# Cross-attention in a Perceiver block: score steps in pairs, other first loads, and the second half's sums gathered on VectorE

**Trace summary.** One profiled execution on the slowest core, in us unless ns is written; L12 is line 12 of the kernel. 1 busy time (PEld: TensorE's weight loads), 2 busy tenths in 40 slices (PEclk: granted clock), 3 DMA queues, 4 the chain that ended last, 5 costly groups with the idle time before them and its releaser, 6 DMA issues.

```text
span 98.9 us, 2206 instructions; the slowest of 8 cores (95.2 to 98.9 us)
## 1 busy us (share of the span) xinstructions
PE 87.0 (88%) x904; PEld 59.0 (60%) x904; DVE 51.3 (52%) x110; ACT 38.8 (39%) x89; POOL 30.6 (31%) x50
## 2 busy tenths in 40 slices
PE   5955799998879999999999969995998999899980
PEld 2333498676677887778778748671545363535520
DVE  0442962799975676305299799007360237124820
ACT  0525923563222244575446444420653164214210
POOL 6000002029970000966729807450020060003000
PEclk9999855799999999999999999999999999999999
DMA  1969999998400000000000000000000000000001
GB/s 37 235 207 332 284 314 214 278 287 282 172 7 0 0 0 0 7 0 7 0 0 7 3 3 10 0 0 0 7 0 0 0 0 0 0 7 0 0 0 27
DMA packets 3114, 6.74 MB, mean 68 GB/s; under 512 B 344, under 2 KB 1824, under 8 KB 2976
## 3 DMA queue, kind: packets, MB, share of 16 engines
q1 hardware_dynamic: 2736, 6.20, 21.8%
q10 hardware_dynamic: 368, 0.40, 1.7%
HBM read 6.53 MB, written 0.07 MB: 67 GB/s over the span
## 4 chain that ended last, share of the span: by engine, by line
PE 65%; DVE 18%; DMA 7%; ACT 4%; issue 2%; SPq 1%; DVEq 0%
PE banks L515 8%; PE banks L529 8%; DMA raw<-ctx_dram 7%; PE banks L418 7%; PE banks L432 7%; DVE maxima L896 6%; PE banks L511 5%; PE banks L376 4%; PE banks L703 4%; PE banks L545 3%; PE banks L686 2%; PE banks L675 2%; DVE k_lo L881 2%; PE banks L393 2%; PE banks L471 2%
## 5 line engine op out<-in xcount | busy, mean ns | idle before, releaser
L356 POOL TENSOR_TENSOR p_sum<-probs 128x256 f32<-128x256 f32 x24 | 17.5, 751 | 19.1 <-ACT probs L786 13.0
L786 ACT ACTIVATE probs<-banks 128x512 f32<-128x512 f32 (+1 forms) x28 | 14.3, 564 | 13.1 <-PE banks L515 13.1
L896 DVE TENSOR_REDUCE maxima<-banks 128x4 f32<-128x1792 f32 (+3 forms) x9 | 14.8, 1639 | 7.7 <-PE banks L483 5.0
L376 PE MATMUL banks<-ident_b 128*128 128x512 bf16 x41 | 11.7, 381 | 0.0
L529 PE MATMUL banks<-probs,v 128*32 128x128 f32 (+1 forms) x208 | 8.6, 279 | 0.0
L432 PE MATMUL banks<-wv_hi,ctx_hi 128*128 128x256 f32 (+1 forms) x26 | 7.9, 303 | 0.0
L753 ACT ACTIVATE v<-banks 128x512 f32<-128x512 f32 (+1 forms) x7 | 4.0, 566 | 9.8 <-PE banks L432 9.8
L432 PE MATMUL banks<-wv_lo,ctx_hi 128*128 128x256 f32 (+1 forms) x26 | 7.3, 282 | 0.0
L515 PE MATMUL banks<-qb_hi,k_hi 64*128 64x256 f32 (+1 forms) x52 | 7.3, 277 | 0.0
L515 PE MATMUL banks<-qb_hi,k_lo 64*128 64x256 f32 (+1 forms) x52 | 7.3, 276 | 0.0
L418 PE MATMUL banks<-ctx_hi,wk_hi 128*128 128x448 f32 (+2 forms) x16 | 5.5, 433 | 2.0 <-ACT ctx_hi L736 2.0
(11 more groups left out here) (175 smaller groups left out, 155.9 us busy)
## 6 DMA issues: line engine op xcount, KB each, us to landing
ew<-expert_w_dram SPq DMA_DIRECT2D x1, 2048.0 KB, 16.7
raw<-ctx_dram SPq DMA_DIRECT2D x2, 448.0 KB, 8.1
raw<-ctx_dram SPq DMA_DIRECT2D x1, 450.0 KB, 9.8
lqkv<-l_wqkv_dram SPq DMA_DIRECT2D x1, 384.0 KB, 10.8
wk<-wk_dram SPq DMA_DIRECT2D x1, 256.0 KB, 3.1
raw<-ctx_dram SPq DMA_DIRECT2D x1, 256.0 KB, 4.6
wq<-wq_dram ACTq DMA_DIRECT2D x1, 256.0 KB, 8.5
wv<-wv_dram SPq DMA_DIRECT2D x1, 256.0 KB, 10.3
```

What stands on the lines that cost most here:

```text
L356: pool.tensor_tensor(p_sum[n // 2 % PS][w][:], at[:, 0], at[:, 1], ALU.add).then_inc(psum_ready, 1)
L376: pe.matmul(idle, what[:], what[:].unsqueeze(1).to_broadcast([P, 4, P]), start=True, stop=True)
L786: act.activation(probs[s % PR][w][0:r, 0:n].rearrange("p t m -> p (t m)"), s_banks(s)[w][0:r, 0:n * 2 * P], ACT.Exp, scale=DH ** -0.5).the ...
L896: dve.tensor_reduce(out, src[:, :, 0:at.stop - at.start], AX.X, ALU.max).then_inc(m_taken, 1)
```

**Old kernel.**

- median of 3: 99.98 us
- profiled execution: time, span of its slowest core (6): 100.68 us, 98.9 us
- spans of the eight cores: 95.2 to 98.9 us
- busy: TensorE, VectorE, ScalarE, GpSimd: 88%, 52%, 39%, 31%
- the chain that ended last: TensorE, VectorE, DMA: 65%, 18%, 7%
- first scores of step 1 start, last weighing ends, on core 6: 38.84 us, 66.8 us
- prepare_out on VectorE: 49.14 to 55.3 us
- finish_sums(0) on VectorE: 55.79 to 57.67 us
- a centring of latent weights: reduce, scale, subtract: 57.58 to 59.19 us
- one maxima reduction of 128x1792: 2.03 us
- GpSimd's adds of 128x256 (24): 17.5 us, 751 ns each

**Computes.**

```python
# x (8, 64, 256), ctx (8, 1601, 256); 16 heads of 16
x = x + xattn(layernorm(x), ctx, ctx)      # the change acts here
x = x + attn(layernorm(x))                 # a global latent and a local attention layer
x = x + ffn(layernorm(x))                  # 8 experts, top 1

def xattn(q, k, v):
    qh, kh, vh = heads(q @ Wq + bq), heads(k @ Wk + bk), heads(v @ Wv + bv)
    scores = einsum('bhsd,bhtd->bhst', qh, kh) / sqrt(16)
    attn = softmax(scores)                 # over the 1601 context rows
    return merge(einsum('bhst,bhtd->bhsd', attn, vh)) @ Wo + bo
```

**Modification.** Four things are changed. (1) First loads: ScalarE loads its function table ahead of its DMA issues; wq is loaded by SyncE behind context chunk 1; chunk 1 is split before the normalisation of x; the FRONT list turns x one K item later, q likewise, and takes maxima later among the V items; three warm matmuls follow ("K", 1, 0). (2) Scores are issued in pairs, and the weighings and adds of two steps follow together. (3) combine_up moves from step 8 to behind the first weighing, in a bank of its own. (4) In the second half steps 7 to 11 are gathered on VectorE into p_all, which TensorE adds up once; step 12 is added directly from probs (both tiles), and GpSimd adds only the first half's steps.

```diff
+def added(s):
+    return len(tiles(STEPS[s][1])) == 2 and s < NK
+def gathered(s):
+    return NK <= s < NS - 2
...
-FRONT = [("K", 0, 0), ("K", 1, 0), ("X",), ("K", 0, 1), ("Q",), ("K", 1, 1), ("K", 0, 2), ("M", 0, 0), ("K", 1, 2), ("K", 0, 3),
-         ("M", 0, 1), ("K", 1, 3), ("V", 0), ("M", 0, 2), ("V", 1), ("V", 2), ("M", 0, 3), ("V", 3), ("V", 4), ("V", 5),
-         ("SHIFT", 0), ("V", 6), ("M", 1, 0), ("V", 7), ("V", 8), ("M", 1, 1), ("V", 9), ("V", 10), ("V", 11),
+FRONT = [("K", 0, 0), ("K", 1, 0), ("K", 0, 1), ("X",), ("K", 1, 1), ("Q",), ("K", 0, 2), ("K", 1, 2), ("M", 0, 0),
+         ("K", 0, 3), ("M", 0, 1), ("K", 1, 3), ("V", 0), ("V", 1), ("M", 0, 2), ("V", 2), ("V", 3), ("V", 4), ("M", 0, 3),
+         ("V", 5), ("V", 6), ("V", 7), ("SHIFT", 0), ("V", 8), ("M", 1, 0), ("V", 9), ("M", 1, 1), ("V", 10), ("V", 11),
          ("M", 1, 2), ("V", 12)]
...
             load_context(0)
             load_context(1)
+            sp.dma_start(flat(wq), io["wq"]).then_inc(wq_loaded, 16)
             load_context(2)
...
             def add_up(s):
...
+                if gathered(s):
+                    if gathered(s + 1):
+                        return
+                    pe.wait_ge(gather_done, s - NK + 1)
+                    src = [p_all[p // 2][:] for p in range(PAIRS)]
+                elif added(s):
+                    pe.wait_ge(psum_ready, 2 * s + 2)
+                    src = [p_sum[s % PS][p // 2][:] for p in range(PAIRS)]
                 else:
                     pe.wait_ge(p_ready, 2 * s + 2)
...
+                    if item == ("K", 1, 0):
+                        keep_clock(3, what=warm)
...
+            for b, batch in enumerate(BATCHES):
+                for item in batch:
                     if item[0] == "S":
                         score(item[1])
...
+                if b:
+                    weigh(2 * b - 1)
+                weigh(2 * b)
+                for s in (2 * b - 3, 2 * b - 2):
+                    if s >= 0:
+                        add_up(s)
+                if b == 0:
                     combine_up()
-                elif s == 10:
+                elif b == 6:
                     project_bias()
                     project_out(0)
             for s in range(NS - 3, NS):
...
+            act.preload_act_table_set("natural_log_exp_and_others")
             act.dma_start(x_in[0:NQ, :], io["x"]).then_inc(x_loaded, 16)
             act.dma_start(const[:, 0:C_ROPE], io["table"]).then_inc(const_loaded, 16)
-            act.dma_start(wq[:].rearrange("p c n -> p (c n)"), io["wq"]).then_inc(wq_loaded, 16)
-            act.preload_act_table_set("natural_log_exp_and_others")
...
             split_hi(0)
+            split_hi(1)
             act.wait_ge(const_loaded, 16)
             act.wait_ge(mv_ready, 1)
             inv_sqrt(x_scale[:], x_log[:], mv[0:NQ, 0, 1:2], x_scaled, 1.0, eps(0, NQ))
-            split_hi(1)
...
+            def gather(s):
+
+                dve.wait_ge(p_ready, 2 * s + 2)
+                at = probs[s % PR]
+                if s == NK:
+                    dve.tensor_tensor(p_all[0][:], at[0][:, 0], at[0][:, 1], ALU.add)
+                    dve.tensor_tensor(p_all[1][:], at[1][:, 0], at[1][:, 1], ALU.add).then_inc(gather_done, 1)
+                else:
+                    dve.wait_ge(gather_done, s - NK)
+                    dve.tensor_tensor(p_all[0][:], p_all[0][:], at[0][:, 0], ALU.add)
+                    link(dve.tensor_tensor(p_all[1][:], p_all[1][:], at[1][:, 0], ALU.add))
+                    dve.tensor_tensor(p_all[0][:], p_all[0][:], at[0][:, 1], ALU.add)
+                    dve.tensor_tensor(p_all[1][:], p_all[1][:], at[1][:, 1], ALU.add).then_inc(gather_done, 1)
...
             prepare_out()
+            gather(NK)
+            gather(NK + 1)
             finish_sums(0)
+            gather(NK + 2)
             dve.wait_ge(wol_loaded, 16 * 2)
             centre(wo_lat[0], wo_mean[:, 2:4], 2)
-            dve.wait_ge(comb_full, 1)
-            for c in range(DC):
...
+            gather(NK + 3)
             centre(wo_lat[1], wo_mean[:, 4:6], 2)
+            gather(NK + 4)
             finish_sums(1)
```

More of the change, by code:

```diff
@@ L144, in perceiver @@
         p_sum = [[sb(f"p_sum{i}{w}", [P, 2 * P]) for w in range(2)] for i in range(PS)]
+        p_all = [sb(f"p_all{w}", [P, 2 * P]) for w in range(2)]
         o_sum, o_rec, o_all, o_n = (sb(n, [P, DC, NQ]) for n in ("o_sum", "o_rec", "o_all", "o_n"))
@@ L199, in perceiver @@
         o_ps = bank[6:8]
-        out_ps = comb_ps = bank[6]
+        out_ps, comb_ps = bank[6], bank[7]
         x_loaded, x_again_loaded, const_loaded, late_loaded = (
@@ L226, in perceiver @@
         psum_ready, sums_done, o_full = sem("psum_ready"), sem("sums_done"), sem("o_full")
+        gather_done = sem("gather_done")
         o_ready, out_full = sem("o_ready"), sem("out_full")
@@ L349, in _ @@
             for s, (c, k) in enumerate(STEPS):
-                if len(tiles(k)) == 2:
+                if added(s):
                     for w in range(2):
@@ L490, in turn_maxima @@
                     banks_taken(("SHIFT", 0))
+                else:
+                    pe.wait_ge(comb_taken, DC)
                 pe.wait_ge(negmax_ready, c + 1)
@@ L535, in add_up @@
                 c, k = STEPS[s]
[L536 to L540, removed]
+                if gathered(s):
[6 more added lines that the diff above has]
+                    src = [p_sum[s % PS][p // 2][:] for p in range(PAIRS)]
                 else:
                     pe.wait_ge(p_ready, 2 * s + 2)
[L543 to L547, removed]
+                    src = [probs[s % PR][p // 2][:, j] for j in range(len(tiles(k))) for p in range(PAIRS)]
+                r = rows(tiles(k)[0])
+                for i, part in enumerate(src):
+                    p = i % PAIRS
+                    ins = pe.matmul(o_ps[c][32 * p:32 * p + 32, P:2 * P], ones_f[0:r], part[0:r, p % 2 * P:(p % 2 + 1) * P],
+                                    start=False, stop=(k == NK - 1), skip_group_check=True)
+                if added(s):
+                    ins.then_inc(sums_done, 1)
+                elif k == NK - 1:
+                    ins.then_inc(o_full, 1)
             def project_bias():
                 pe.wait_ge(bias_ready, 1)
-                pe.wait_ge(comb_taken, DC)
+                pe.wait_ge(o_ready, 1)
                 for i, part in enumerate((bv_wo_hi, bv_wo_lo)):
@@ L565, in combine_up @@
                 pe.wait_ge(up_loaded, 16)
-                pe.wait_ge(o_ready, 1)
+                pe.wait_ge(v_ready, NK)
                 for c in range(DC):
@@ L584, in _ @@
                     turn_maxima(0)
[L585 to L590, removed]
+            for b, batch in enumerate(BATCHES):
+                for item in batch:
                     if item[0] == "S":
                         score(item[1])
-                        return
                     elif item[0] == "R":
@@ L763, in _ @@
                     keep_k_hi(*item[1:])
-                    if item == ("K", 1, 0):
+                    if item == ("K", 0, 1):
                         split_hi(2)
@@ L780, in _ @@
                     act.wait_ge(pv_done, s - PR + 1)
-                    if len(tiles(STEPS[s - PR][1])) == 2:
-                        act.wait_ge(psum_ready, 2 * (s - PR - (s - PR > NK - 1)) + 2)
+                    if added(s - PR):
+                        act.wait_ge(psum_ready, 2 * (s - PR) + 2)
+                    elif gathered(s - PR):
+                        act.wait_ge(gather_done, s - PR - NK + 1)
                     else:
@@ L921, in finish_sums, with keep_combined @@
                 dve.tensor_tensor(o_n[:, c], o_all[:, c], o_rec[:, c], ALU.mult).then_inc(o_ready, 1)
+            def gather(s):
[4 more added lines that the diff above has]
+                    dve.tensor_tensor(p_all[1][:], at[1][:, 0], at[1][:, 1], ALU.add).then_inc(gather_done, 1)
+                else:
+                    dve.wait_ge(gather_done, s - NK)
[3 more added lines that the diff above has]
+                    dve.tensor_tensor(p_all[1][:], p_all[1][:], at[1][:, 1], ALU.add).then_inc(gather_done, 1)
+            def keep_combined():
+                dve.wait_ge(comb_full, 1)
+                for c in range(DC):
+                    dve.tensor_scalar(w_lat[0][:, c, :, QH:QKV],
+                                      comb_ps[:, c * P:(c + 1) * P].rearrange("p (h n) -> p h n", h=2),
+                                      norm[:, 0, c:c + 1], None, ALU.mult).then_inc(comb_taken, 1)
             def prepare_out():
@@ L953, in _ @@
                     dve.tensor_copy(xn_t[:].rearrange("p c q -> p (c q)"), turn_x_ps[:, 0:DC * NQ]).then_inc(xt_ready, 1)
+                elif item[0] == "Q":
                     split_lo(2)
-                elif item[0] == "Q":
                     split_q()
-                    split_lo(3)
                 elif item[0] == "K":
                     if item == ("K", 0, 0):
```

(16 more changed lines are left out.)

**After the run.** Run time went up by 2.3%.

The changed kernel takes 102.21 us (median of 4, 101.89 to 102.52) where the kernel before takes 100.08 us (median of 4, 99.95 to 100.77). Some executions on this chip fall into a slower state, as one of the four after (101.94 us) did, so the ratio, 1.0233 with a 95% interval of 1.015 to 1.0316, is of the others alone. The kernel is slower by some 2 us. The forecast was 97.2 us.

A forecast was written before the change was run, and what follows sets the result against it. The projections and the score steps were taken to bound the end: 99.98 - 3.0 - 0.2 = 96.8 us, stated as 97.2 us because the slowest of eight cores counts and one may keep a low stretch; range 95.0 to 99.4 us.

The forecast's parts named there:

- take 1.2 us: Score steps, after TensorE's wait for VectorE: remaining sums and last weighing take 1.2 us, ending the half near 66.5 us.
- a side way: Strongest way to slower: long wait halves the tail's clock, one core loses its early clock; 102.0 us; slower by over 1%: 0.09.
- 3.0 us for the projections: Projections: core 6 loses 3.3 us to half clock; after VectorE's maxima take part back, the gain counted is 3.0 us.
- x was to load 1.3 us later: First loads: x and the table load about 1.3 us later, but are used later too.
- 1.5 us for a gather: Second-half score steps: VectorE's adds of 128x256, estimated at 0.37 us each, take 1.5 us a step.
- 11 us for the queue: VectorE from step 8's probabilities: four gathers (6.0), finish_sums (1.9), two centrings (3.2), some 11 us, ending near 65.3 us.
- a wait of 2.7 us: Before the last sums: TensorE has waited about 2.7 us for VectorE when its queue ends near 65.3 us.
- the gain of 0.2 us: Score steps: the half ends near 66.5 us instead of 66.8 us, gaining about 0.2 us; the wait eats the rest.
- TensorE's 3.3 us: Score steps: TensorE alone would gain 3.3 us from paired steps, the removed combination wait and fewer adds.
- 1.5 us of switching: Score steps: pairing saves about six 0.20 us idle switches to scores and six shorter ones, 1.5 us.
- the early combination 0.96 us: Score steps: TensorE's wait of 0.96 us ahead of the combination goes.
- One add instead of five: Second-half sums on TensorE: five adds become one, the last pair is read twice; 0.8 us less.

**Why the prediction was wrong.**

**The main cause.** The change put the second half's sums into VectorE's queue, in turn with two centrings of later weights, and TensorE, done with all else, waits 3.63 us for the last of them on every core. During that wait or right behind it the granted clock falls to 0.50, which makes the rest dearer too. With the sums back on GpSimd and all else as changed, the kernel took 97.43 us; with only the two centrings moved out of the gathers' way, the sums still on VectorE, 97.32 us (before, on the same chip: 100.80 us). The changed kernel itself takes 102.21 us, beside 100.08 us before. On its slowest core the stretch from the scores of step 1 to the last weighing takes 28.4 us, and 24.8 us with GpSimd's sums; the stretch behind it 34.3 and 32.6 us.

**The step that failed: what follows the wait was priced at full clock.** The prediction let the last sums and the last weighing "take 1.2 us" and put nothing down for the part behind them. It had the wait right ahead of them and knew, from the early stretch, that gaps cost the clock; but it kept the fall as a side way and put 0.09 on a slower kernel. The fall came on all eight cores: the clock is 0.50 to 0.71 in the window from 64 to 68 us. On core 6 the last sums and the weighing took 2.3 us, and on the slowest core the part behind them took 34.3 us instead of 32.6 us. With sixteen matmuls on a constant tile put into the wait, which add nothing to the result and leave the sums as late as before, the clock stayed 1.00, the last sums and the weighing took 1.3 us, and the kernel took 99.99 us against 100.80 us before: its profiled execution was 2.3 us shorter than the changed kernel's.

So of the 4.7 us between the slowest cores of the changed kernel (100.6 us) and of the one with GpSimd's sums (95.9 us), the wait, net of the sums that TensorE saves, is 2.8 us (27.6 against 24.8 us from step 1's scores to the last weighing, both at full clock). The half clock is 2.4 us: 0.8 us in that stretch, 28.4 us against 27.6 us with the matmuls in the wait, and 1.6 us behind it. The projections give 0.5 us of it back.

The Trainium skill says of TensorE's clock, in "TensorE: Matmul & The Clock Gate", section "Part 1: The HAM clock gate", that the throttled clock is the default and activity releases it. The trace agrees: 1.00 up to the wait, 0.50 during or behind it, and 1.00 throughout where the wait is filled with matmuls.

**The second step that failed: 3.0 us for the projections.** The prediction priced the lost clock of the slowest core and took that as the gain of the kernel. The slowest core reached step 1's scores only 0.9 us sooner, the median core 0.8 us (38.1 to 37.3 us). After the change six of eight cores do keep the clock from 8 to 20 us, but cores 0 and 3 lose it from 8 us on (0.60 and 0.61 in the window from 8 to 12 us). And the new order isn't as fast at full clock: the first maxima start at 18.25 us on core 1 after, at 16.98 us on core 5 before, both at clock 1.00, and step 1's scores at 36.3 and 35.1 us. Which of the new order's parts costs this was not tested. One reading was off without a place in the sum: x was to load 1.3 us later behind the function table, but its issue starts at 0.77 us where it started at 0.74 us, beside the table load and not behind it, and on core 6 it lands 0.4 us later.

**The wait was foreseen, and sized 0.9 us too short.** The prediction counted 1.5 us for a gather, 11 us for the queue, and a wait of 2.7 us. Measured are 1.5 us, 10.8 us (52.9 to 63.7 us) and 3.63 us: by the same events TensorE came 0.7 us sooner than thought, and the last gather 0.2 us later. So the gain of 0.2 us that the prediction had left for the score steps was not there: with the clock kept, the stretch was still 0.2 us longer than before (27.6 against 27.4 us). The sum wasn't of one piece either, since TensorE's 3.3 us less a wait of 2.7 us make 0.6 us and not 0.2 us. And the last weighing before ended on core 6 at 66.7 us (66.26 us and 0.40 us long), not at 66.8 us.

The Trainium skill, "VectorE: DVE Perf Modes", section "The TRN2 errata", gives for an fp32 tensor_tensor of N columns (N + 151)/0.96 ns; for 256 columns an estimate by it is 424 ns. The trace agrees, with 0.42 us each. Two that follow without a wait start 0.34 us apart in the trace, though, and the queue goes by that.

**How the misses add up.** On the slowest core the forecast had 3.0 us less up to step 1's scores, 0.2 us less in the score steps and nothing behind them. Measured are 0.9 us less, 1.0 us more and 1.6 us more. Of these 4.9 us the half clock is 2.4 us, the projections 2.1 us, and the wait 0.4 us.

**What held.** Issuing scores in pairs was to save 1.5 us of switching, the early combination 0.96 us, together 2.5 us: with both and the sums on GpSimd the stretch from step 1's scores to the last weighing fell from 27.4 to 24.8 us, 2.6 us. The two weren't run apart, and the 0.20 us from which the 1.5 us was counted is idle time of the weight loads; the matmuls at the same place show none, so only the total is shown. One add instead of five was to save 0.8 us on TensorE: with the sums on VectorE and the centrings moved, and the 0.97 us of waiting left there taken off, the stretch would be 0.8 us shorter still. The way to slower that was named, a long wait and a half clock for the tail while a core still loses its early clock, is what core 0 shows. It was given 102.0 us; 102.21 us were measured. No sum stood behind the 102.0 us, so that it came this close is in part luck. The mechanism was named and the odds on it were wrong.

**What to carry to other kernels.**

Work that moves to an engine "with room" goes into a queue, and what counts is when its last piece leaves that queue, behind everything placed in it; put what the critical engine waits for ahead of what is needed only later. Where a forecast has TensorE idle for some microseconds, price what follows at half the clock too, or fill the wait with matmuls, and give that case a real share of the odds: here a wait of 3.63 us cost the clock on eight of eight cores, while with the centrings moved the waits of 0.97 and 1.10 us at and just behind the same place left it at 1.00. A gain read on the slowest core counts only as far as the next slowest lets it.

**What was not expected of the hardware.**

- The low clock outlasts its cause by different times on the cores of one execution: the same wait of 3.63 us was followed by a clock of 0.59 from 64 to 68 us and 1.00 from 68 to 72 us on core 6, and of 0.50 from 64 to 72 us on core 0, though both then go through the same program.
- Whether a core loses the clock in the projections differs from core to core too: with paired steps, the sums on GpSimd and the first loads of the kernel before, four of eight cores lost it, and their starts of step 1's scores lie between 36.1 and 38.3 us, those of the other four between 35.2 and 36.4 us.
- With paired steps and the sums on GpSimd the stretch from step 1's scores to the last weighing took 24.8 us on all sixteen cores of two runs, one with the new first loads and one with the old, and the part behind it 32.6 to 32.7 us; what varies lies ahead of it.
